# Twenty matmuls of ones ahead of the work, and a new order of turns between two streams

## The chip, the cores and the metric

One Trainium2 chip, 8 cores, all running the same program on their own share of the batch. The metric is the device time in microseconds of the slowest core.

## The reference, cut to what matters

Each core computes 4 of the 32 sequences (256 tokens of 256 features each). There are two layers:

```python
x = x + xattn0(layernorm(x), ctx)     # 16 heads of 16, 77 context tokens, softmax
x = x + ffn0(layernorm(x))            # quantized: 256 -> 1024, depthwise conv of 3 taps, silu, -> 256
x = x + xattn1(layernorm(x), ctx)
x = x + moe(layernorm(x))             # sigmoid gate, 4 of 16 experts in 2 of 4 groups, one shared expert

def ffn0(x):                          # weights ternary, activations rounded to 8 bits by rows
    h = bit_linear(x, w1); h = silu(conv1d(h)); return bit_linear(h, w2)
def moe(x):                           # all experts are computed, weighted by comb (0 where not chosen)
    h = silu(x @ w1[e].T) * (x @ w3[e].T); y = sum_e comb[:, e] * (h @ w2[e].T)
```

## The kernel before, in words

A core's 1024 tokens are two **streams**, 0 and 1, of 512 tokens each. Both go through the same list of steps (`front_steps`, `expert_steps`, `stream_steps`, lines 75 to 128). For every stream these are:

- `ln, keys, kblk, vals, xT, q`: layer norm, keys and values of the context, transposes and queries;
- attention 0, by four tiles of 128 tokens and three chunks of heads: `sc` (scores on PE, line 593; maximum and subtraction on DVE, lines 1106 and 1112; Exp on ACT, line 786), `pt` (transposes of the probabilities, PE line 606, read out by ACT line 769), `av` (PE line 620, DVE lines 1120 and 1123), `oT` and `wo` (PE lines 634 and 646, DVE line 1135);
- the feed-forward layer: `lnf`, `keys 1` and `vals 1` of the second attention, `quant` (9 short turns of DVE), `xsT`, then `ffh 0` to `ffh 9`: PE line 674, convolution taps on ACT (lines 795 and 802), on DVE (lines 973 and 977) and on POOL (line 1350), Silu on ACT (line 809), transposes on PE (line 684) and maxima on DVE (line 984); then `mx`, `sbc` (PE line 659 spreads the scales), `q2` (DVE lines 1204 and 1215), and `w2` (PE line 697, DVE line 1222);
- `ln 1, xT, q` and attention 1, in the same way;
- `mln, mT, gate, gateT`, the routing on DVE (`route`, 13 turns, lines 1013 to 1060), and 17 experts: `h1` and `h3` (PE line 733; Silu on ACT line 919; POOL line 1359; DVE line 1263), `u` (ACT line 928, POOL line 1365), `y` (PE line 747), with `split` (ACT line 899, DVE line 1239) of the expert weights that SP loads (line 404). Every product of the experts is made in three passes of high and low halves.

Each engine has a generator per stream whose steps are cut into **turns** by `yield`. What an engine executes is a fixed program: `merge` walks a string of 0s and 1s (`TURNS`) and each digit gives the next turn to that stream:

```python
for g in TURNS[engine]:
    next(programs[int(g)], None)
```

A digit whose stream has no turn left issues nothing. The numbers of turns are: SP 30 and 29, PE 172 and 171, ACT 131 and 131, DVE 201 and 190, POOL 58 and 49. An engine waits at a turn whose semaphore isn't up yet, whatever stands behind it. Each stream has four PSUM banks of its own, A to D; PE claims one when its last use has been read out.

At the start, SP and ACT issue the first transfers, and PE waits for the context and for the first weights of the keys (line 531); ACT issues four transfers of feed-forward weights (`load_ffn`, line 771) behind the layer norm of stream 0 and ahead of its `keys` read-out (line 825). `ones` is a tile of 128x128 that DVE sets in its second instruction (line 1064, semaphore `dve_setup`), and that the program uses later in line 555.

## Time and profile before

| | us |
|---|---|
| median of 2 runs | 367.84 (367.23 to 368.46) |
| the profiled execution's own time | 370.03 |
| its span on the slowest core (core 5) | 368.2 |
| spans of the 8 cores | 364.4 to 368.2 |
| mean granted TensorE clock, by core | 0.980 to 0.986 |
| PE / DVE / ACT / POOL busy | 90 / 62 / 48 / 45 % of the span |

The span runs from the first to the last instruction of a core; the execution's own time is 1.8 us longer. The profile counts an engine as busy while an instruction runs on it. PE's matmuls overlap in it, since each is shown with the time it takes to drain, so a busy PE isn't a PE at its peak. The granted clock is the share of 2.4 GHz that TensorE was given; 0.5 is 1.2 GHz. The records of the clock begin with its first change: the 1.00 shown for the first 15 us is no record of that time, and the pace of the matmuls has to tell it.

### The profile page before, as it was taken

The page shows a single profiled execution, that of the slowest core. Times are in us where ns is not written, and L with a number is a line of the kernel's source. Part 1 is how long each engine was busy: PE and PEld are TensorE (multiplying, and loading weights), DVE is VectorE, ACT ScalarE, POOL GpSimd, SP SyncE. Part 2 cuts the span into 40 slices and gives each one's busy share as a digit, 9 for nine tenths or more (in the row PEclk, how much of TensorE's full clock was granted, in tenths as well). Part 3 has the DMA queues.
Part 4 walks back from the last instruction along what each step waited for, and adds up shares of the span by engine and source line. Part 5 has one row for each costly group of instructions (what it writes and reads, how often), then busy time and mean ns, then how long its engine had stood idle before and what let it go on. Part 6 is the DMA issues. An engine that isn't in the chain of part 4 may idle for free.

```text
span 368.2 us, 5288 instructions; the slowest of 8 cores (364.4 to 368.2 us)
## 1 busy us (share of the span) xinstructions
PE 332.6 (90%) x1924; PEld 269.7 (73%) x1924; DVE 227.2 (62%) x493; ACT 178.1 (48%) x304; POOL 165.6 (45%) x130
## 2 busy tenths in 40 slices
PE   0999999998678668899999988999999999999994
PEld 0745888986456345676889856888898988889884
DVE  2408978577999986984876675364345344445333
ACT  1464555365877414374675562544445434543440
POOL 0478039712455155032000112586576566485871
PEclk9999999999999786999999999999999999999999
DMA  7996000011370000010014103422635855538003
GB/s 170 245 159 153 10 2 0 2 17 19 35 257 0 2 0 0 2 43 3 0 44 128 43 2 118 130 83 93 247 112 156 156 188 142 142 106 170 26 0 116
DMA packets 33445, 30.60 MB, mean 83 GB/s; under 512 B 22354, under 2 KB 25452, under 8 KB 33420
## 3 DMA queue, kind: packets, MB, share of 16 engines
q1 hardware_dynamic: 31620, 27.32, 28.7%
q10 hardware_dynamic: 1800, 2.94, 3.2%
q8 instruction: 16, 0.26, 0.3%
q14 instruction: 9, 0.07, 0.1%
HBM read 28.51 MB, written 1.74 MB: 82 GB/s over the span
## 4 chain that ended last, share of the span: by engine, by line
PE 54%; DVE 10%; ACT 4%; issue 1%; POOL 1%; POOLq 0%; DVEq 0%; ACTq 0%
PE bank_A L733 12%; PE bank_B L733 12%; PE bank_C L747 6%; PE bank_D L747 6%; PE bank_D L620 4%; PE bank_C L606 2%; DVE arena L1204 2%; PE bank_A L593 2%; PE bank_B L593 2%; PE bank_B L646 1%; ACT xn L838 1%; DVE am_block L984 1%; DVE arena L1215 1%; PE bank_A L697 1%; PE bank_B L674 1%
## 5 line engine op out<-in xcount | busy, mean ns | idle before, releaser
L1239 DVE TENSOR_TENSOR w_lo<-raw_w,w_hi 128x768 fp32r<-128x768 f32 x34 | 40.8, 1209 | 34.5 <-ACT w_hi L899 34.5
L1359 POOL TENSOR_TENSOR arena<-arena 128x512 f32<-128x512 f32 x32 | 46.0, 1446 | 28.9 <-ACT arena L919 19.6
L1365 POOL TENSOR_TENSOR u_lo<-arena,u_hi 128x512 fp32r<-128x512 f32 x34 | 45.8, 1351 | 25.0 <-ACT u_hi L928 25.0
L928 ACT ACTIVATE u_hi<-arena 128x512 fp32r<-128x512 f32 x34 | 21.4, 632 | 65.6 <-DVE arena L1263 59.1
L1288 POOL TENSOR_TENSOR rstd<-var_eps,neg_half 128x4 f32<-128x4 f32 x8 | 8.1, 1014 | 95.4 <-DVE var_eps L965 95.4
L1263 DVE TENSOR_TENSOR arena<-arena,bank_B 128x512 f32<-128x512 f32 x34 | 23.1, 686 | 44.0 <-POOL arena L1359 41.8
L769 ACT ACTIVATE arena<-bank_C 128x512 f32<-128x512 f32 (+2 forms) x50 | 25.9, 526 | 40.2 <-PE bank_C L606 35.9
L620 PEld LDWEIGHTS bank_D<-vals,arena 128*128 128x128 f32 (+1 forms) x320 | 39.0, 192 | 2.1 <-issue 1.7
L620 PE MATMUL bank_D<-vals,arena 128*128 128x51 f32 (+3 forms) x320 | 39.1, 269 | 0.0
L899 ACT ACTIVATE w_hi<-raw_w 128x768 fp32r<-128x768 f32 x34 | 27.9, 835 | 0.5 <-PE bank_D L747 0.5
L733 PE MATMUL bank_A<-xmT_hi,w_hi 128*128 128x512 f32 x68 | 27.1, 399 | 0.3 <-ACT arena L919 0.3
L733 PE MATMUL bank_A<-xmT_hi,w_lo 128*128 128x512 f32 x68 | 26.7, 393 | 0.0
L733 PE MATMUL bank_B<-xmT_hi,w_hi 128*128 128x512 f32 x68 | 26.5, 390 | 0.0
L733 PE MATMUL bank_A<-xmT_lo,w_hi 128*128 128x512 f32 x68 | 26.5, 390 | 0.0
L733 PE MATMUL bank_B<-xmT_hi,w_lo 128*128 128x512 f32 x68 | 26.5, 389 | 0.0
L733 PE MATMUL bank_B<-xmT_lo,w_hi 128*128 128x512 f32 x68 | 26.5, 389 | 0.0
L606 PEld LDWEIGHTS bank_C<-ident,arena 128*128 128x128 f32 (+1 forms) x160 | 19.0, 141 | 9.9 <-ACT arena L769 3.0
L606 PE MATMUL bank_C<-ident,arena 128*128 128x128 f32 (+1 forms) x160 | 25.0, 277 | 0.4 <-ACT arena L786 0.3
L786 ACT ACTIVATE arena<-arena 128x924 f32<-128x924 f32 (+1 forms) x32 | 21.6, 712 | 7.3 <-DVE arena L1112 7.3
L919 ACT ACTIVATE arena<-bank_A 128x512 f32<-128x512 f32 x34 | 19.5, 590 | 10.2 <-PE bank_A L733 10.2
L1106 DVE TENSOR_REDUCE mx<-bank_A 128x6 f32<-128x462 f32 (+1 forms) x24 | 13.7, 574 | 15.8 <-PE bank_A L593 15.7
L593 PE MATMUL bank_B<-arena 128*128 128x308 f32 (+2 forms) x64 | 21.2, 436 | 0.6 <-DVE arena L1112 0.6
(172 smaller groups left out, 825.0 us busy)
## 6 DMA issues: line engine op xcount, KB each, us to landing
raw_w<-in_moe_w SPq DMA_DIRECT2D x34, 384.0 KB, 4.3
arena<-comb_rows SPq DMA_DIRECT2D x16, 512.0 KB, 6.5
raw_w<-in_ff_w ACTq DMA_DIRECT2D x4, 512.0 KB, 7.9
att_w<-in_att_w SPq DMA_DIRECT2D x6, 256.0 KB, 5.9
xin<-in_x SPq DMA_DIRECT2D x4, 256.0 KB, 7.5
out<-xr SPq DMA_DIRECT2D x4, 256.0 KB, 2.5
v_rows_scratch<-v_keys SPq DMA_DIRECT2D x4, 154.0 KB
v_rows<-v_rows_scratch SPq DMA_DIRECT2D x8, 72.0 KB, 3.0
```

The costliest lines, as they stand in the source:

```text
L593: mm = nc.tensor.matmul(bank[b][:, (lo - h0) * CTX:(hi - h0) * CTX], st.qT[:, o, t * P:(t + 1) * P], st.kblk[:, seq, o, lo - 8 * o:hi - 8 ...
L606: mm = nc.tensor.transpose(bank["C"][0:n, j * P:(j + 1) * P], st.prob[:, t % 2, r:r + n], ident[:])
L620: mm = nc.tensor.matmul(bank["D"][:, lo * VW:(hi + 1) * VW], st.probT[0:n, i, :], st.vals[0:n, t // (T // NB), c, 0:hi - lo + 1, :].rearra ...
L733: mm = nc.tensor.matmul(bank[b][:], w[:, k, :], x[:, k, :], start=j == 0, stop=j == 3 * KD - 1)
L747: mm = nc.tensor.matmul(st.yb[t // 2][:, t % 2 * D:(t % 2 + 1) * D], u[:, n % 2, t * P:(t + 1) * P], st.w2(w, n), start=n == 0 and j == 0 ...
L769: return nc.scalar.activation(out, src, func, **kw).then_inc(st.bank_free[b], 1)
L786: nc.scalar.activation(part, part, ACT.Exp, scale=HD ** -0.5).then_inc(st.p_ready, 1)
L899: nc.scalar.activation(st.w_hi[:, n % SPLIT_SLOTS, :], st.raw[:, n % RAW_SLOTS, :], ACT.Copy).then_inc(st.hi_ready, 1)
L1239: nc.vector.tensor_tensor(st.w_lo[:, n % SPLIT_SLOTS, :], st.raw[:, n % RAW_SLOTS, :], st.w_hi[:, n % SPLIT_SLOTS, :].bitcast(F32), ALU.su ...
L1263: nc.vector.tensor_tensor(st.m_t[:, n % 2, :], st.m_silu[:, n % 2, :], bank["B"][:], ALU.mult).then_inc(bank_free["B"], 1)
L1359: nc.gpsimd.tensor_tensor(st.m_silu[:, n % 2, :], st.m_silu[:, n % 2, :], st.comb_b[:, c % 2, j, :], ALU.mult).then_inc(st.u_ready, 1)
L1365: nc.gpsimd.tensor_tensor(st.u_lo[:, n % 2, :], st.m_t[:, n % 2, :], st.u_hi[:, n % 2, :].bitcast(F32), ALU.subtract).then_inc(st.ulo_read ...
```

## The change

Behind PE's helper functions and ahead of its first turn, PE waits for `dve_setup` and then multiplies `ones` (128x128, fp32) by itself 20 times into bank A of stream 0, each with `start=True`, so nothing of it is kept. And all five strings of `TURNS` are new. No step is added, removed or altered, and within one stream the order is the same; only which stream's turn comes next differs. The strings of ACT, DVE and POOL are 20, 44 and 12 digits shorter: in the old ones these digits found a stream that was through, at the very end, and issued nothing.

```diff
--- before.py
+++ after.py
@@ -42,6 +42,7 @@
 BIG = 3.0e38
 TAKEN = 2.0e38
 LAG = 2
+AHEAD = 20
 CHUNK = 2
 CHUNKS = ((0, 6), (6, 6), (12, 4))
 RAW_SLOTS, SPLIT_SLOTS = 3, 3
@@ -132,21 +133,20 @@
 
 
 TURNS = {
-    "sp": "01010001110011001001100101010010000101010001111011111010011",
-    "pe": "0010110011001100110000000011010011111100000000011101111000000100101000000110100110111011111111101100"
-           "1100000001000010011011011111111001001101000011010100000000000100010101001001010000110111111011010011"
-           "1111100100011111011100111111111011000010010111010100010110010101010010111110000100100010010001000001"
-           "0110101011101110111110111110001001111110011",
-    "act": "0000111010110010001010111000001110110000100001011111011011000100001000010000001101101111111111111000"
-           "1000000000010101100100001101100111100011111100111011111110100101001101100010010010101000111000111110"
-           "0001100001001000000011001101011010111011111111111010000110011000001101011101111011",
-    "dve": "0001110100010110100101000100100010010001010100001101000000110101010101010000011010001101000001011010"
-           "0011110001111111100010010000010000011000010000111001110100100000100000001111010010110011111111111111"
-           "1111111011000101001100100100000000001010101000110110101111011011011111010110011111101100011110111100"
-           "0000000000001111111111111110001001010010111000011100001000000111110011111110110100101110000000010011"
-           "01001011110101011101010111101100101",
-    "pool": "0101100010000000010010000001111100111100100100100101001101101010000100100001001010111110110111100101"
-           "0110110000100111111",
+    "sp": "01010001010001000110100001001001101101001011110110111110011",
+    "pe": "0001101010100101001010010101101011101001110010000100011001000001000001000101001110011111111010011010"
+           "0111000010000000011110011110011111101001100100000001111000000010011001100010100000100111001000000101"
+           "0011111110111011010110101110110111101101001011000010010110001010101010010101010101100101101110101110"
+           "1011101101001110101011101011110011111110011",
+    "act": "0000110110110001101010010110101000101000010010011101110011000100000001000000100111111111111101001110"
+           "1100000000001111010000010100100100001101110101111010110110111101000100001001001000101001001001100010"
+           "11110011001101011101101111010110100111011010101011111100111111",
+    "dve": "0001011100000011110101001000101010100010100100110001010100010000010001000100111001000101100000000101"
+           "0010100010101100010100001000001000100111110000100000010010000011010111100001111111111111101110001011"
+           "1001111110111111100011111010000000001101100100101001010100101000100001111110111000100001010000110101"
+           "1111101011001111001010111111011101110100100101011001011101110011101011101010011111011110011",
+    "pool": "0100110010000000010000010001101101111010000000100000010001010101010110110110101101110110011100111011"
+           "0110111",
 }
 
 
@@ -515,6 +515,10 @@
                 for b in banks:
                     pe.wait_ge(st.bank_free[b], st.emptied(b, key))
 
+            pe.wait_ge(dve_setup, 1)
+            for _ in range(AHEAD):
+                nc.tensor.matmul(streams[0].bank["A"][:, 0:P], ones[:], ones[:], start=True, stop=True)
+
             def program(st):
                 bank, bank_full = st.bank, st.bank_full
                 for s in st.steps:
```

Written out as turns (number in the string, from 0; "0:" or "1:" is the stream), these places differ most. Between them the same turns are at most a few places apart.

| engine | before | after |
|---|---|---|
| PE, start | 2 `1:keys`, 3 `0:xT`, 4 `1:vals`, 5 `1:xT`, 6 `0:q D`, 7 `0:q C`, 8 and 9 `1:q`, 10 `0:sc` | 2 `0:xT`, 3 `1:keys`, 4 `1:vals`, 5 `0:q D`, 6 `1:xT`, 7 `0:q C`, 8 `1:q D`, 9 `0:sc`, 10 `1:q C` |
| PE, into the feed-forward | 82 to 84 `1:av, av, oT`, 85 `0:vals 1`, 91 to 94 of stream 1, 95 `0:xsT`, 98 `0:ffh 0` | 82 `0:vals 1`, 83 to 85 `1:av, av, oT`, 91 `0:xsT`, 93 `0:ffh 0` |
| PE, feed-forward | 109 `1:xsT`, 114 to 137 `1:ffh`, 131 to 135 `0:w2`, 138 `0:xT`, 139 `1:sbc`, 140 and 141 `0:q`, 142 `0:sc` | 117 `1:xsT`, 118 to 140 `1:ffh`, 121 to 128 `0:w2`, 135 `0:xT`, 137 and 138 `0:q`, 141 and 142 `0:sc, sc`, 143 `1:sbc` |
| DVE, feed-forward | 106 `0:ffh 0`, 110 to 123 `1:quant`, 135 to 187 `1:ffh` between `0:q2` and `0:w2`, 188 to 206 `1:mx` and `1:q2` alone, 207 `0:sc` | 100 `0:ffh 0`, 119 to 141 `1:quant`, 142 to 163 `0:q2`, 153 to 187 `1:ffh`, of these 175 to 188 with no turn of stream 0 between, 189 to 219 `0:sc` between `1:mx` and `1:q2` |
| DVE, at 227 | `0:split 0` | `0:split 0`: the turns ahead of it are the same ones |
| PE, end of attention 1 | 216 `0:oT`, 220 and 221 `0:wo`, 230 to 233 `1:oT, wo`, 231 `0:mT`, 236 `0:h1 0`, 244 `1:h1 0` | 198 to 201 `0:oT, wo`, 209 `0:mT`, 216 `0:gateT`, 218 `0:h1 0`, 222 `1:sc 3.2`, 242 to 245 `1:oT, wo`, 256 `1:h1 0` |
| ACT, there | last Exp 151, 160 `0:gate`, 162 `0:h1 0`, 167 `1:h1 0` | 149 `0:gate`, 151 `0:h1 0`, 155 and 156 Exp of stream 1, 162 `0:h1 1` |
| DVE, there | 298 to 310 `0:gate`, 313 to 325 `1:gate` | 279 to 296 `0:gate`, 294 the subtraction of `1:sc 3.0`, 320 to 335 `1:gate` |
| PE, last turns | 339 to 342 `0:y, 0:y, 1:y, 1:y` | the same |
| POOL, start | 2 `0:kblk`, 3 and 4 `1:kblk`, 5 `0:kblk` | 2 and 3 `0:kblk`, 4 and 5 `1:kblk` |
| SP | 9 `1:ln 1` (three loads of experts), 10 `0:ln 1` | 8 `0:ln 1`, 10 to 12 `0:load`, 13 `1:ln 1` |

## Rows read from the trace of the kernel before

**Rows 1.** windows: us, length, busy us (PE, PEld, DVE, ACT, POOL), clock, DMA, GB/s
```profile
28.50:88.00 59.50, 57.48 (x384) 47.86 (x384) 48.35 (x110) 28.02 (x52) 26.73 (x16) 1.00 0.17 31
88.00:161.70 73.70, 57.57 (x301) 41.02 (x301) 65.14 (x149) 41.40 (x68) 28.45 (x26) 0.91 0.15 37
161.70:227.40 65.70, 63.40 (x392) 49.85 (x392) 44.68 (x124) 38.89 (x70) 8.37 (x7) 1.00 0.15 44
227.40:363.20 135.80, 134.86 (x786) 119.07 (x784) 61.33 (x78) 58.26 (x94) 89.98 (x65) 1.00 0.46 127
```

**Rows 2.** timeline of PE, start: start us, us, what [idle before <-releaser]
```profile
8.55 2.39 PE L531 MATMUL bank_C<-ctxT,att_w 128*128 128x154 f32 x8 [8.55 <-DMA att_w<-in_att_w]
11.55 3.70 PE L542 MATMUL bank_D<-att_w,ctxT 128*77 128x256 f32 x8 [0.60 <-DMA att_w<-in_att_w]
...
17.22 1.89 PE L542 MATMUL bank_D<-att_w,ctxT 128*77 128x256 f32 x8
19.02 0.30 PE L510 MATMUL bank_A<-ident,xn 128*128 128x128 f32 x1
...
20.57 0.27 PE L510 MATMUL bank_B<-ident,xn 128*128 128x128 f32 x1
...
27.56 0.94 PE L593 MATMUL bank_A<-arena 128*128 128x462 f32 x2
```

**Rows 3.** windows: two us at the low granted clock
```profile
140.00:142.00 2.00, 2.00 (x11) 1.80 (x11) 0.00 (x0) 1.43 (x3) 2.00 (x3) 0.50 0.00 0
```

**Rows 4.** timeline of PE around the two falls of the clock
```profile
125.54 0.79 PE L674 MATMUL bank_B<-xsT_hi,w_hi 128*128 128x512 f32 x1 [2.85 <-DVE arena L977]
...
139.04 0.45 PE L510 MATMUL bank_A<-ident,xn 128*128 128x128 f32 x1 [3.20 <-ACT xn L838]
...
140.92 1.92 PE L659 MATMUL bank_D<-ident,inv 128*128 128x128 f32 x8
```

**Rows 5.** timeline of ACT and its DMA issues in the same stretch
```profile
14.76 0.64 ACTq L775 DMA_DIRECT2D conv_b<-in_conv_b  x1
15.50 0.67 ACT L825 ACTIVATE kT<-bank_C,att_bcol 128x154 f32<-128x154 f32 x2 [1.81 <-issue]
17.31 0.60 ACT L769 ACTIVATE arena<-bank_A 128x512 f32<-128x512 f32 x1 [1.13 <-PE bank_A L510]
```

**Rows 6.** lines of POOL by form: the masked keys
```profile
L1319 POOL TENSOR_TENSOR arena<-kT,headmask 128x616 f32<-128x616 f32 x16 | 19.1, 1220 | 2.7 <-ACT kT L825 2.6
```

**Rows 7.** waits of DVE, 28 to 162 us: total us, times, longest
```profile
DVE arena L1204 <- PE bank_D L659: 3.4, 1, 3.4
DVE v_keys L1095 <- PE bank_D L542: 2.0, 1, 2.0
DVE arena L977 <- ACT arena L802: 1.6, 2, 0.8
DVE xsT_lo L1169 <- ACT xsT_hi L873: 1.4, 1, 1.4
```

**Rows 8.** the chain of waits: start us, us, a turn of av and h1
```profile
204.76 0.84 PE bank_D L620 x8
...
236.09 1.39 PE bank_A L733 x6
```

**Rows 9.** the page, costliest groups: one form of the score reductions
```profile
L1106 DVE TENSOR_REDUCE mx<-bank_A 128x6 f32<-128x462 f32 (+1 forms) x24 | 13.7, 574 | 15.8 <-PE bank_A L593 15.7
```

**Rows 10.** timeline of ACT at a table load
```profile
90.84 2.08 ACT L838 ACTIVATE xn<-xr,shift,rstd 128x256 f32<-128x256 f32 x4
92.94 1.28 ACT L809 ACT_TABLE_LOAD   x1
```

**Rows 11.** timeline of DVE, stream 0's routing, first and last of its chain
```profile
214.83 0.22 DVE L1013 TENSOR_SCALAR xin<-bank_C 128x64 f32<-128x64 f32 x1 [0.69 <-PE bank_C L717]
...
218.48 0.23 DVE L1060 SCALAR_TENSOR_TENSOR xin<-xin 128x64 f32<-128x64 f32 x1
```

**Rows 12.** the page: the loads of expert weights, KB each, us to landing
```profile
raw_w<-in_moe_w SPq DMA_DIRECT2D x34, 384.0 KB, 4.3
```

## The prediction, made before the change was run

> **What bounds the kernel now.** I read the windows by stage first, then the waits of DVE, then the timeline where both are idle. The reader is to see in the windows [rows 1] that the bound changes hands. From 28.5 to 88.0 us PE is busy 57.5 of 59.5 us and DVE 48.4: PE is the bound. From 88.0 to 161.7 (the two feed-forward layers) it is DVE: 65.1 of 73.7 us, PE only 57.6, at a mean granted clock of 0.91. From 161.7 on PE is busy 63.4 of 65.7 and then 134.9 of 135.8 us. The work of no engine changes, so a new order can win only idle time: at most 2.3 + 0.9 = 3.2 us after 161.7, 73.7 - 65.1 = 8.6 us of DVE before it, some at the entry to that stage, and the slow start. DVE's turns ahead of its turn 227 (`0:split 0`, which ends this stage) are the same in both orders; so what the order is worth there is the change in DVE's idle time up to that turn.
>
> **The start.** PE's first matmul waits until 8.55 us for a transfer; the 8 matmuls of `0:vals` begin at 11.55 after another one and take 3.70 us, while the same 8 of stream 1 take 1.89 at 17.22 [rows 2]. Twice the pace: PE ran at 1.2 GHz until about 15 us and at 2.4 GHz after. The 20 new matmuls have the form of the eight of line 659, which took 1.92 us at a granted clock of 0.50 [rows 3, 4], so 20 take 20/8 x 1.92 = 4.8 us. They can begin at about 1 us, when `ones` is set, and end at about 6, ahead of 8.55: they cost nothing, with 2.5 us to spare. What they give is the clock, if it rises in these 4.8 us and is still up after 2.5 us of nothing and the wait at 11.55. That is open: in this trace the clock was low again after PE had idled 2.85 us, and again after 3.20 us [rows 3, 4]. If it stays up, `0:vals` is 3.70 - 1.89 = 1.8 us shorter (the keys before it wait for the transfer of `vals` anyway). If it falls, nothing. The time is that of the slowest of 8 cores, and one without the gain is enough to lose much of it.
>
> The order adds something by itself. The 8 transposes of `1:xT` reach from 19.02 to 20.57 + 0.27, 1.8 us [rows 2], where the 8 matmuls of the same size at 1.2 GHz took 1.92 [rows 4], so about 1.0 at the full clock: they wait for ACT. `0:q D` now stands ahead of them and fills 0.7 of the 0.8 us. ACT can't give much more: its DMA issues end at 14.76 + 0.64 = 15.40, the key read-out follows to 16.17, and the first read-out of `xT`, at 17.31, can come 1.1 us earlier at most [rows 5]. So the scores of line 593, at 27.56 [rows 2], start 0.7 (clock low) to 2.5 us earlier (0.7 + 1.8). PE is the bound behind them, so the lead is kept. POOL now makes both parts of `0:kblk` first, 4 x 1.22 = 4.9 us from about 16.2 [rows 5, 6], and has the first part for `1:sc` at about 23.5, ahead of its turn on PE: nothing. I take **1.5**.
>
> In a sentence that nothing else needs: the Trainium skill ("TensorE: Matmul & The Clock Gate", What's actually happening) puts the ramp penalty at under 1% of a typical kernel span, which here is 3.7 us; the rows' 1.8 lies inside it.
>
> **The entry to the feed-forward.** DVE waits 2.0 us for `0:vals 1` and 1.4 us for `0:xsT` [rows 7]. PE now runs `0:vals 1` ahead of two `av` turns and an `oT` of stream 1; one such `av` of 8 matmuls is 0.84 us, the other one has 12, so 1.3 [rows 8]; with the `oT` some 2.5 us, more than the wait of 2.0. The postponed PE work goes into the stage where PE has room. `0:xsT` moves up 4 turns too, but its wait is for ACT's read-out and DVE's own scaling, which stay. Gain 0 to 3.4; I take **2.0**, the wait for `vals`.
>
> **The middle of the feed-forward.** DVE's longest wait is 3.4 us for `1:sbc` [rows 7]: behind it in the old order stands `1:q2` alone, and ahead of it on PE is `0:xT`, which itself waited 3.20 us for ACT and then ran at 1.2 GHz [rows 4]. In the new order `0:xT, q, sc, sc` come before `1:sbc` and DVE has score turns of stream 0 between `1:mx` and `1:q2`: three between the last `mx` and the first `q2`, at about 0.57 us each [rows 9], 1.7 us, against a `sbc` of 8 matmuls at full clock, about 1 us. That covers it. Gain 0 to 3.4; I take **3.0**. With fuller PE the low clock shrinks as well (0.91 over 73.7 us is 2 x 0.09 x 73.7 = 13 us at 1.2 GHz, of which most lies beside a busy DVE): 0 to 3, I take **1.0**.
>
> Against it: DVE's turns 175 to 188 are now `1:ffh` with no turn of stream 0 between, and a lone stream has a chain through PE, ACT, DVE and POOL at each step. The old order had two waits for the taps, 0.8 us each [rows 7]; the lone stretch has the turns of `ffh 4` to `9`, so up to four more, 0 to 3 us; I take **-1.5**. So this stage: +2.0 + 3.0 + 1.0 - 1.5 = **4.5 us less**.
>
> **The end of attention 1 and the experts.** Stream 0 now starts its experts while stream 1 is in attention. Two costs. First, Silu and Exp alternate on ACT: Silu for `0:h1 0` (turn 151), Exp for stream 1 (155), Silu for `0:h1 1` (162), two table loads more at 1.28 us [rows 10], 2.6 us of ACT; it is busy 38.9 of the 65.7 us there [rows 1], and `av`, `wo` and `h1` of the other stream stand on PE meanwhile, so I expect it covered. Uncovered it costs 2.6. Second, PE's turn 222 (`1:sc 3.2`) needs the bank that DVE frees in its turn 294, behind almost all of `0:gate`: 214.83 to 218.71, 3.9 us, plus a score reduction of 0.6 [rows 9, 11] and hand-overs, about 5.5, while PE has from `gateT` to there two turns like h1 at 1.39, an `av` at 0.84, a score and a transpose [rows 8], about 4.5. A stall of 1.0 us, 0 to 5.5. Third, SP issues stream 1's first three loads of experts behind three of stream 0 that wait for its `split`; a load lands 4.3 us after its issue [rows 12], and ACT has 9 turns from `0:split 2` (130) to `1:split 0` (140), DVE as many: 0 to 1, I take 0. Against these stand the 3.2 us that PE idles there now, of which the routing's share should be filled by stream 0's or 1's other turns. Net 0, between 3.2 less and 2.6 + 5.5 + 1 = 9.1 more. The last four turns of PE are the same, so the tail is too.
>
> In sentences of its own: the Trainium skill ("ScalarE: Activation LUTs", What ACT_TABLE_LOAD costs) puts a switch at about 2.66 us, as the load is followed by a drain, so two would be 5.3. The trace has the load beginning 0.02 us after ACT's last work ended at 92.92 and lasting 1.28 [rows 10]; the drain would need to be behind it. By the page the cover would have to be twice as long.
>
> **The sum.** 1.5 + 4.5 + 0 = 6.0 us less. Of the profiled execution's 370.0 us this leaves 364.0. The median of the runs shown, 367.8, is 2.2 below that execution, so I predict **361.8**.
>
> **The rivals.**
> 1. *The new waits of the lone stream eat the gain* (24 in 100). The lone stretch costs 3 for 1.5, the clock gives nothing, and half of the entry's and of `sbc`'s gain comes back as a wait one turn on: 1.5 + 1.0 + 1.5 - 3 = 1.0 less, 366.8. For it: both engines are nearly full in turn, so every wait closed uncovers the next. Against it: the 3.4 us wait is one gap, with PE slow and DVE idle in it.
> 2. *DVE is never idle in its stage* (15 in 100). All 8.6 us go, and the 2.0 at the entry, and 1.5 at the start: 12.1 less, 355.7. For it: 65.1 us of work are there to be packed. Against it: the chain through four engines has to be covered everywhere.
> 3. *Slower: the experts begin too early* (12 in 100). ACT's loads hold back the read-outs of stream 1's `pt`, so PE has no turn to fill stream 0's routing with: the loads show whole (2.6), and so does the way from `gateT` to turn 222 (5.5). -6.0 + 8.1 = 2.1 more, 369.9. It decides from the point where these stalls pass 6.0. For it: PE has next to no idle time to hide anything in after 161.7. Against it: the turns of h1 and h3 there need no Exp.
> 4. *The table switch has its drain* (2 in 100): ACT's extra time is what a load took twice over, 4 x 1.28 = 5.1 us, half of it uncovered: 361.8 + 2.6 = 364.4. The page above speaks for it, [rows 10] against.
> 5. The change doesn't do what it says (the clock is 1.2 GHz for `0:vals` all the same) is inside the forecast: then 0.7 at the start for 1.5, and 362.6.
>
> **How the numbers follow.** The forecast has 47 in 100. All best ends together give 2.5 + 3.4 + 3.4 + 3 + 3.2 = 15.5 less, all worst 0.7 less and 3 + 9.1 more, 11.4 more; neither is likely whole. The prices of rivals 2 and 3 are just in: **355.5 to 370.0**. Two per cent, about what a measurement of this kernel can tell from no change, are 7.4 us: faster means below 360.5, slower above 375.2. Below 360.5 are rival 2 (15) and four tenths of the forecast (19): 34 in 100. Above 375.2: 3. Within: 63.
>
> **What the profile after would show.** The start: 20 matmuls ending by about 6 us and `0:vals` in 1.9 us (clock kept) or 3.7 (lost); the first line 593 before 27. The entry: no 2.0 us wait of DVE for line 542. The middle: no wait for line 659 over 1 us, and line 1239's first instruction, which closed the stage at 161.7, at about 156. ACT: six table loads instead of four, with PE not waiting behind line 786. Wrong I would be if DVE's waits for taps (lines 802 and 795) summed to over 3 us, or if PE idled over 4 us between its first line 733 and the end of attention 1, or if the stretch of experts alone were no longer full.

## The result, and the profile of the changed kernel

The changed kernel takes 371.27 us (median) beside 368.17 us for the kernel before on the same chip. The ratio of the runs is 1.0093, with a 95% interval of 1.0072 to 1.0114: 0.9% or 3.4 us slower, which is small, but clear of the noise. (Some executions run slower as a whole, at a lower granted clock on the cores of a die; the ratios leave them out, so that the ratio of quant_late rests on two executions, that of both_fixes on three, and quant_early, with one, has none.) I had predicted 361.8 us, 6.0 us less, in a range of 355.5 to 370.0. The sign was wrong and the time lies outside the range.

The windows of the changed kernel, cut at its own marks (first scores, first feed-forward product, first expert weights, first expert product `y`), columns as in [rows 1]:

```profile
24.60:83.70 59.10, 56.62 (x366) 45.77 (x364) 48.38 (x106) 28.70 (x53) 28.90 (x19) 1.00 0.23 35
83.70:161.40 77.70, 62.73 (x327) 46.69 (x328) 65.32 (x153) 41.85 (x70) 28.20 (x26) 0.89 0.11 20
161.40:218.00 56.60, 55.21 (x336) 42.63 (x335) 37.12 (x95) 35.59 (x61) 8.01 (x6) 1.00 0.16 47
218.00:364.80 146.80, 144.57 (x842) 126.46 (x840) 71.06 (x104) 63.01 (x105) 97.68 (x67) 1.00 0.47 128
```

In the second line, the stretch bound by VectorE (DVE) now spans 77.7 us for 65.3 us of DVE work, where [rows 1] had 73.7 for 65.1: the same work with 12.4 us of idle time in place of 8.6. In the last window TensorE (PE) is idle for 2.2 us of 146.8, where it was 0.9 of 135.8.

The start, in the timeline of PE:

```profile
1.07 6.97 PE L520 MATMUL bank_A<-ones 128*128 128x128 f32 x40 [1.07 <-DVE ones L1068]
9.24 1.29 PE L535 MATMUL bank_C<-ctxT,att_w 128*128 128x154 f32 x8 [1.20 <-DMA att_w<-in_att_w]
11.59 1.95 PE L546 MATMUL bank_D<-att_w,ctxT 128*77 128x256 f32 x8 [1.07 <-DMA att_w<-in_att_w]
...
24.57 0.94 PE L597 MATMUL bank_A<-arena 128*128 128x462 f32 x2
```

The 20 matmuls make 40 records and last 6.97 us. `0:vals` takes 1.95 us for 3.70 [rows 2], so the clock stayed up in this core, and the first scores come at 24.57 for 27.56.

The waits of DVE from 24.6 to 161.6 us (total us, times, longest), against [rows 7]:

```profile
DVE arena L981 <- ACT arena L806: 6.1, 3, 2.6
DVE arena L977 <- ACT arena L799: 2.3, 2, 2.1
DVE v_keys L1099 <- PE bank_D L546: 2.1, 1, 2.1
...
DVE am_block L988 <- PE bank_C L688: 1.4, 1, 1.4
```

The 3.4 us wait for stream 1's scales is gone, but the waits for taps (the two lines with ACT as the releaser) went from 2.0 us (1.6 in [rows 7], and 0.4 for line 973) to 8.4 in all. A wait for the maxima (`am_block`) of 1.4 us is new, and the `v_keys` wait, 2.0 us before, is still there with 2.1.

One core's profile is a poor ruler here, as the cores differ by up to 5 us at the start. So the table takes four marks (the first scores L593, the first feed-forward product L674, the first expert weights L1239 and the last expert product `y` L747, at their lines before) by their start on each of the eight cores, and gives the mean in us. It holds the experiments too.

| kernel | scores | ffh | expert weights | last y | ratio to before (95%) |
|---|---|---|---|---|---|
| before | 28.1 | 88.1 | 161.6 | 361.9 | 1 |
| changed | 23.8 | 82.8 | 160.6 | 362.8 | 1.0093 (1.0072 to 1.0114) |
| warm_old | 27.4 | 87.3 | 160.7 | 361.0 | 0.9998 (0.9987 to 1.0008) |
| order_cold | 25.3 | 84.6 | 162.0 | 365.7 | 1.0155 (1.0133 to 1.0177) |
| new_start | 24.4 | 86.2 | 159.6 | 360.1 | 0.9966 (0.9952 to 0.9981) |
| new_to_ffn | 23.9 | 82.9 | 160.5 | 361.1 | 1.0024 (1.0008 to 1.0040) |
| new_tail | 27.1 | 87.1 | 162.1 | 364.0 | 1.0091 (1.0077 to 1.0105) |
| comb_first | 24.6 | 83.8 | 161.2 | 362.2 | 1.0042 (1.0023 to 1.0061) |
| attn1_first | 24.5 | 86.2 | 164.8 | 365.4 | 1.0122 (1.0101 to 1.0144) |
| fill_ffn | 24.4 | 83.6 | 160.6 | 362.2 | 1.0073 (1.0051 to 1.0095) |
| quant_early | 24.0 | 83.1 | 167.1 | 367.7 | none |
| both_fixes | 24.9 | 83.9 | 168.6 | 369.5 | 1.0270 (1.0182 to 1.0358) |
| lead_only | 24.4 | 86.5 | 159.8 | 360.0 | 0.9998 (0.9971 to 1.0025) |
| quant_late | 24.1 | 85.8 | 162.2 | 362.4 | 1.0077 (1.0059 to 1.0094) |
| gap_filled | 24.8 | 86.5 | 162.2 | 362.9 | 1.0051 (1.0032 to 1.0069) |
| sbc_first | 23.7 | 85.5 | 159.6 | 359.9 | 1.0013 (0.9999 to 1.0026) |
| sbc_fill | 24.8 | 86.5 | 161.3 | 361.5 | 1.0006 (0.9989 to 1.0024) |
| new_start_b | 24.4 | 86.1 | 159.2 | 359.6 | 0.9971 (0.9951 to 0.9990) |
| bridge_old | 26.3 | 86.2 | 159.5 | 359.8 | 0.9989 (0.9971 to 1.0007) |
| bridge_start | 23.6 | 85.4 | 158.8 | 359.2 | 0.9954 (0.9941 to 0.9967) |

Two things help in reading it. The profiled execution of the kernel before took 370.03 us, 1.9 over its median, and that of the changed one 370.57, 0.7 under its own: a difference between the two traces is 2.6 us too kind to the change. And where the new order runs in the feed-forward stretch, its first product stands ahead of stream 1's last attention steps, so the `ffh` column compares only kernels with the same order there.

### The profile page after: what moved, and what is told of

It reads as the page before. It is cut to its first block, busy times and chain, and to the rows that moved or that the text cites. A ratio compares the mean times of both kernels' runs of the same rounds, so it can differ in the third digit from the quotient of the medians.

```text
span 368.5 us, 5370 instructions; the slowest of 8 cores (363.9 to 368.5 us)
## 1 busy us (share of the span) xinstructions
PE 339.8 (92%) x1964; PEld 276.9 (75%) x1964; DVE 229.7 (62%) x493; ACT 179.1 (49%) x306; POOL 172.5 (47%) x130
## 4 chain that ended last, share of the span: by engine, by line
PE 43%; DVE 12%; ACT 6%; DMA 5%; POOL 3%; issue 2%; DVEq 0%; ACTq 0%
PE bank_B L737 10%; PE bank_A L737 10%; PE bank_C L751 6%; PE bank_D L751 5%; DMA arena<-comb_rows 4%; PE bank_D L624 2%; DVE arena L1208 2%; ACT xn L842 2%; PE bank_B L597 1%; PE bank_C L610 1%; PE bank_A L597 1%; DVE arena L1219 1%; PE bank_B L650 1%; PE bank_D L578 1%; DVE w_lo L1243 1%
## 5 line engine op out<-in xcount | busy, mean ns | idle before, releaser
L1369 POOL TENSOR_TENSOR u_lo<-arena,u_hi 128x512 fp32r<-128x512 f32 x34 | 48.5, 1431 | 45.4 <-ACT u_hi L932 45.4
L1243 DVE TENSOR_TENSOR w_lo<-raw_w,w_hi 128x768 fp32r<-128x768 f32 x34 | 44.3, 1306 | 36.6 <-ACT w_hi L903 36.3
L1363 POOL TENSOR_TENSOR arena<-arena 128x512 f32<-128x512 f32 x32 | 50.0, 1571 | 22.3 <-DMA arena<-comb_rows 13.4
L624 PEld LDWEIGHTS bank_D<-vals,arena 128*128 128x128 f32 (+1 forms) x320 | 40.5, 197 | 1.5 <-issue 0.4
L624 PE MATMUL bank_D<-vals,arena 128*128 128x51 f32 (+3 forms) x320 | 40.6, 273 | 0.0
L610 PE MATMUL bank_C<-ident,arena 128*128 128x128 f32 (+1 forms) x160 | 26.2, 281 | 5.5 <-ACT arena L790 3.8
L737 PE MATMUL bank_B<-xmT_hi,w_hi 128*128 128x512 f32 x68 | 27.1, 398 | 1.8 <-DVE arena L1267 1.8
L1354 POOL TENSOR_TENSOR arena<-arena 128x510 f32<-128x510 f32 x8 | 10.3, 1292 | 38.2 <-DVE arena L981 38.2
L737 PE MATMUL bank_A<-xmT_hi,w_hi 128*128 128x512 f32 x68 | 27.4, 403 | 0.0
L1110 DVE TENSOR_REDUCE mx<-bank_A 128x6 f32<-128x462 f32 (+1 forms) x24 | 13.9, 578 | 13.1 <-PE bank_A L597 13.1
L597 PE MATMUL bank_A<-arena 128*128 128x308 f32 (+2 forms) x64 | 21.6, 450 | 0.1
```

The lines of the kernel that those rows point to most:

```text
L597: mm = nc.tensor.matmul(bank[b][:, (lo - h0) * CTX:(hi - h0) * CTX], st.qT[:, o, t * P:(t + 1) * P], st.kblk[:, seq, o, lo - 8 * o:hi - 8 ...
L610: mm = nc.tensor.transpose(bank["C"][0:n, j * P:(j + 1) * P], st.prob[:, t % 2, r:r + n], ident[:])
L624: mm = nc.tensor.matmul(bank["D"][:, lo * VW:(hi + 1) * VW], st.probT[0:n, i, :], st.vals[0:n, t // (T // NB), c, 0:hi - lo + 1, :].rearra ...
L737: mm = nc.tensor.matmul(bank[b][:], w[:, k, :], x[:, k, :], start=j == 0, stop=j == 3 * KD - 1)
L1243: nc.vector.tensor_tensor(st.w_lo[:, n % SPLIT_SLOTS, :], st.raw[:, n % RAW_SLOTS, :], st.w_hi[:, n % SPLIT_SLOTS, :].bitcast(F32), ALU.su ...
L1363: nc.gpsimd.tensor_tensor(st.m_silu[:, n % 2, :], st.m_silu[:, n % 2, :], st.comb_b[:, c % 2, j, :], ALU.mult).then_inc(st.u_ready, 1)
```

## The experiments

The orders are strings of turns that can be spliced where both have done the same turns. `new[a:b]` below means the turns a to b-1 of the new order. Where no other thing is said, a kernel has the 20 matmuls.

### Which part costs

```diff
 warm_old:   every engine  old[:]
 new_start:  pe new[:91]  act new[:54]  dve new[:93]  pool new[:19]  sp new[:8], the rest old
 new_to_ffn: pe new[:155] act new[:110] dve new[:227] pool new[:37]  sp new[:8], the rest old
 new_tail:   old up to those same turns, the rest new
 order_cold: every engine  new[:]
-            for _ in range(AHEAD): ...     (order_cold only)
```

> The 20 matmuls of ones, with the old order of turns on every engine. Theory A (each stretch of the new order has its own price: the start gains about 3 us, the feed-forward stretch gives 3 us back, the experts' stretch loses 1 to 3 us): the matmuls only keep the first projections at the full clock, so 366.0 to 367.5 us, ratio to before 0.994 to 0.999, first V projection in about 1.95 us. Rival B (the matmuls themselves are what costs, by a clock that falls later or by the memory that they keep busy): 369 to 371 us, ratio 1.004 to 1.009, and one more stretch at half clock before 90 us. Rival C (a lead won early is swallowed by a later wait whatever the order): 367.5 to 368.5 us, ratio 0.998 to 1.001, with the first exps of the routing at the same time as before.

> The 20 matmuls and the new order up to the end of attention 0 of stream 0 (TensorE turn 91), the old order behind. Theory A: the lead of 3 us at the first scores and of 3.8 us at the first feed-forward product stays to the end: 364 to 366 us, ratio 0.989 to 0.995. Rival B: 369 to 371 us. Rival C: 367.5 to 368.5 us, the lead gone between 90 and 215 us in a wait of the old order, as 3 us more idle time on TensorE there.

> The 20 matmuls and the new order up to the first steps of attention 1 (TensorE turn 155, VectorE turn 227), the old order behind. Theory A: start +3 us, feed-forward stretch -3 us: 367 to 369 us, ratio 0.997 to 1.003; the loss of the changed kernel that is left sits in the experts' stretch. If the whole loss sits in the feed-forward stretch instead, this kernel takes 370 to 372 us. Rival B: 369 to 372 us, not to be told from that by the time, but by the kernel with the matmuls alone.

> The 20 matmuls, the old order up to TensorE turn 155, the new one from attention 1 on (experts' loads, gate, table loads and shared products among it). Theory A: 368 to 370.5 us, ratio 1.000 to 1.008: the matmuls' gain of about 1 us and a loss of 1 to 3 us between the routing and the end, with a transfer of the routing weights of 8 us or more, over the 6.2 us before. If the tail is harmless: 366 to 367.5 us, as the matmuls alone.

> The new order of turns without the 20 matmuls. The matmuls alone, on the old order, changed the time by a ratio of 0.9998. Theory A (order and matmuls add up, so nearly all of the changed kernel's loss is the order's): 371 to 372.5 us, ratio 1.008 to 1.012, with the first V projections at 3.9 us each and the clock up at 15 to 18 us on every core. Rival (the new order needs the matmuls, as its start is denser): 372.5 to 374 us, ratio over 1.012. Rival (the matmuls harm the new order): under 370 us.

By the ratio the matmuls alone are worth nothing (0.9998), although the mean core keeps a lead of 0.9 us to its last `y` (361.0 for 361.9). The start of the new order gives 1.2 us (0.9966 against 0.9998), its feed-forward stretch costs 2.1 (1.0024 against 0.9966), and its tail costs 2.5 (1.0093 against 1.0024) to 3.4 (1.0091 against 0.9998). Together, 1.2 us gained and 2.1 and 2.5 lost make the 3.4 us. Theory A had the signs of all three right; the start is worth less than the 3 us it claimed, its ratio for new_start (0.989 to 0.995) was missed, and for new_tail (1.000 to 1.008) just missed. Rival B falls. Rival C had the time of warm_old, but falls with new_start, whose gain it had at nothing. On the new order the matmuls are worth 2.3 us (1.0155 against 1.0093), which is where the rival of order_cold, that the new order needs them, had put it. The traces place it in part: the mean lead at the first scores that the matmuls give is 1.5 us there (23.8 for 25.3) and 0.7 on the old order. Why it is larger, no run here shows.

### The tail

```diff
 sp, turns 25 to 28:
 1:cT 0  (store of stream 1's routing rows)
-0:load.10, 0:load.11
 1:cT 1  (their load, broadcast)
+0:load.10, 0:load.11
```

> The changed kernel with one change in SP's order: the load of stream 1's routing rows goes ahead of stream 0's loads of experts 10 and 11, which stood between the store of these rows and their load. Theory D (the two experts' weights, 768 KB, in the queue ahead of the rows cost the 8.88 us and so the 1.8 us stall of TensorE near 263 us and the half clock behind it on some cores): the rows land in 4.5 to 6 us, the stall goes, 369 to 370 us, ratio 1.002 to 1.006. Rival E (the routing of stream 1 is late in itself, and the rows would land no sooner or the experts' weights then come late): 371 us, ratio 1.008 to 1.011, TensorE still waits 1.5 us or more for the shared product there, or for expert 10.

The timeline of the DMA queue in the changed kernel shows what stood between, and the chain of waits what it cost. In the third fence is the stall of PE behind it:

```profile
254.35 0.34 SPq L451 DMA_DIRECT2D comb_rows<-arena  x1
254.73 0.90 SPq L404 DMA_DIRECT2D raw_w<-in_moe_w  x2
255.95 1.58 SPq L424 DMA_DIRECT2D arena<-comb_rows  x3
```

```profile
215.26 5.04 DMA arena<-comb_rows
...
254.35 1.59 DMA comb_rows<-arena
...
255.95 8.88 DMA arena<-comb_rows
264.84 0.07 issue
264.90 1.27 POOL arena L1363
...
266.20 0.70 DVE arena L1267
```

```profile
267.04 0.47 PE L737 MATMUL bank_B<-xmT_hi,w_hi 128*128 128x512 f32 x1 [1.78 <-DVE arena L1267]
```

The load of stream 0's rows at 215.26, with no weights ahead of it, took 5.04 us. The stall of PE is on six of the eight cores (1.4 to 1.8 us); in new_tail it is on all eight (1.2 to 1.8). In comb_first POOL's waits from 160 us on have this line for the rows (total us, times, longest)

```profile
POOL arena L1363 <- DMA arena<-comb_rows: 1.9, 1, 1.9
```

where the changed kernel has

```profile
POOL arena L1363 <- DMA arena<-comb_rows: 13.4, 2, 8.5
```

The 1.78 us stall is gone (PE is busy 10.00 of the 10 us from 260, for 8.22; on the other cores a single wait of 0.3 us is left), POOL goes on 6.0 us after the issue of the load (258.02 to 263.98), and the ratio falls from 1.0093 to 1.0042: 1.9 us. Theory D is shown. The Trainium skill ("DMA: Bandwidth & Descriptors", Queues, rings and completion order) says that descriptors of one ring are consumed in ring order; the 8.88 us against 5.04 and the run without the two loads agree. Of the tail's 2.5 to 3.4 us, 0.6 to 1.5 stay unplaced. By the table's means there is less left: from the first expert weights to the last `y` it is 200.6 us in new_to_ffn, 202.2 in the changed kernel and 201.0 in comb_first.

### The feed-forward stretch

DVE's idle time between the end of stream 0's quantizing and the first expert weights, gap by gap, sums to 8.2 us in new_start (old order there) and 13.1 in new_to_ffn (new order). The difference of 4.9 is about what the stretch differs by (77.6 less 73.4 us in the table). Not all of it is lost time: the stretch of the new order begins 3.3 us earlier, as its first product does, and the expert weights come 0.9 us later. Most of the idle time lies at one place. new_start, then new_to_ffn, in the timeline of DVE:

```profile
89.73 0.75 DVE L982 SCALAR_TENSOR_TENSOR arena<-bank_A,conv_w,arena 128x510 f32<-128x510 f32 x1 [0.80 <-ACT arena L807]
...
91.17 0.75 DVE L982 SCALAR_TENSOR_TENSOR arena<-bank_B,conv_w,arena 128x510 f32<-128x510 f32 x1
...
94.66 1.14 DVE L1164 TENSOR_SCALAR xn<-xn,inv 128x256 f32<-128x256 f32 x4
...
96.24 0.74 DVE L982 SCALAR_TENSOR_TENSOR arena<-bank_A,conv_w,arena 128x510 f32<-128x510 f32 x1
```

```profile
85.60 0.75 DVE L982 SCALAR_TENSOR_TENSOR arena<-bank_A,conv_w,arena 128x510 f32<-128x510 f32 x1 [2.32 <-ACT arena L807]
86.54 0.75 DVE L978 SCALAR_TENSOR_TENSOR arena<-bank_B,conv_w,arena 128x510 f32<-128x510 f32 x1 [0.19 <-ACT arena L800]
88.13 0.26 DVE L1125 RECIPROCAL rsum<-bank_D 128x16 f32<-128x16 f32 x1 [0.84 <-PE bank_D L625]
...
92.72 0.75 DVE L982 SCALAR_TENSOR_TENSOR arena<-bank_A,conv_w,arena 128x510 f32<-128x510 f32 x1 [3.43 <-ACT arena L807]
```

In new_start, stream 1's quantizing (line 1164 and its neighbours) fills DVE from 92 to 96 us, and the tap at 96.24 has no wait; in new_to_ffn the same tap waits 3.43 us. Two theories of why fell, and a third held once it was put more narrowly.

```diff
 attn1_first: new start; then pe old up to turn 98, act 62, dve 106, pool 21; then new to 155/110/227/37; then old
 fill_ffn:    changed kernel, and on PE
+  def fill(st, b, key, n): claim(st, b, key); n matmuls of ones by ones into bank b
+  4 ahead of 1:pt.0.3.2; 2 ahead of each of the last three mx transposes; 5 ahead of sbc, 1:xsT and 1:ffh.0
```

> New start, then the old order only through the end of stream 1's attention 0 (TensorE turns 91 to 98, VectorE 93 to 106), then the new order to the first steps of attention 1, then the old one. It stands beside the kernel with the new order throughout that stretch (1.0024) and the one with the old order throughout it (0.9966). Theory F (the loss of the feed-forward stretch is that stream 0's first products go ahead of stream 1's last attention steps, so that VectorE waits 5 us for stream 0's taps at 84 to 92 us with nothing of stream 1 to do): 366.5 to 368 us, ratio 0.996 to 1.000, VectorE's waits for taps under 3 us before 95 us. Rival G (the loss comes from later turns, where stream 1's quantizing stands 18 to 23 turns later on VectorE and stream 0 runs alone at 100 to 115 us): 368.5 to 370 us, ratio 1.001 to 1.004.

> The changed kernel with more matmuls of ones by themselves, some 36 at the places between 81 and 155 us where TensorE waits before a fall of the clock (ahead of stream 1's last probabilities, of the last max transposes, of the scales, and of stream 1's xsT and first product). They write banks that are free and nobody reads them. Theory H (the longer half clock, 0.5 at 84 to 88, 108 to 118 and 149 to 153 us, is what lengthens the stretch): the first expert work of VectorE comes 2 to 3 us earlier, 368 to 370 us, ratio 1.000 to 1.006. Rival I (VectorE bounds the stretch and TensorE's clock is only its shadow): 371 to 372.5 us, ratio 1.008 to 1.013, although the clock stays up for most of the stretch.

attn1_first comes out worse, 1.0122, outside what either theory said. The wait ahead of the first tap is back to 0.8 us, but DVE's waits for taps only moved to 91 to 103 us (3.7 and 1.6 us the longest): theory F falls. In fill_ffn the clock is indeed up. The changed kernel, then fill_ffn, in windows of the same stretches:

```profile
84.00:88.00 4.00, 4.00 (x17) 3.37 (x15) 1.11 (x3) 2.44 (x4) 0.46 (x1) 0.57 0.02 4
108.00:118.00 10.00, 7.00 (x24) 5.86 (x24) 9.18 (x26) 2.17 (x4) 0.00 (x0) 0.51 0.19 25
```

```profile
84.00:88.00 4.00, 3.23 (x19) 2.46 (x18) 1.95 (x4) 2.53 (x6) 0.00 (x0) 1.00 0.10 9
108.00:118.00 10.00, 7.68 (x56) 6.61 (x54) 9.82 (x29) 2.31 (x4) 0.25 (x1) 1.00 0.15 15
```

The clock went from 0.57 and 0.51 to 1.00, and the stretch from the first product to the expert weights shrinks by 0.8 us only (77.0 for 77.8). But it begins 0.7 us later, and the expert weights start at 160.6 us in both. The ratio, 1.0073, lies between the two theories and its interval overlaps the changed kernel's. Two further stretches of this core, near 135 and 155 us, ran at a lower clock instead; but every core's mean granted clock is at or above its former one (0.977 to 0.995 over the eight cores, for 0.967 to 0.981). The clock is at most a small part.

```diff
 quant_early (on new_to_ffn), dve: 1:vals.1 and 1:quant.0 behind 0:ffh.5 c; quant.1 to .5 behind 0:ffh.5 mag;
   quant.6 and .7 behind 0:ffh.6 mag; quant.8 behind 0:ffh.7 c; xsT behind 0:ffh.7 mag
   pe: 1:xsT, 1:ffh.0, 1:ffh.1 behind 0:ffh.7 mm, 0:ffh.8 mxT, 0:ffh.9 mxT; act likewise
 both_fixes: the same on the changed kernel, with comb_first's edit
```

> The kernel with the new order to the first steps of attention 1 and the old one behind (ratio 1.0024), with stream 1's quantizing taken from 5 to 18 turns earlier on VectorE, in between stream 0's taps, and its transposes and first two products ahead of stream 0's scales on TensorE and ScalarE. Theory G (stream 0 runs alone at 84 to 115 us because stream 1's quantizing is late, and VectorE waits for its taps): the mean time from the first feed-forward product to the first expert weights falls from 77.6 to 74 to 75.5 us, ratio 0.993 to 0.999. Rival J (the loss is in the waits of 84 to 92 us, which this doesn't touch, or stream 0's own delay costs as much): 77 us or more, ratio 1.001 to 1.005.

> The changed kernel with the two edits together: stream 1's quantizing earlier, and its routing rows loaded ahead of the two experts. With theory D (shown: 1.0042 against 1.0093) and theory G both right: ratio 0.996 to 1.001, 367 to 369 us. If only D holds: 1.002 to 1.006.

Both are much slower: the expert weights come at 167 and 169 us. quant_early is read by its trace alone. PE waited 3.3 us for stream 1's scaled rows with stream 0's transposes behind it, and DVE's gaps of 2.4 and 3.4 us at 86 and 93 us stayed. The edit had put filler where DVE was busy and left the gap empty, so it says nothing against theory G at this place. So the place was tested with one engine's order alone, and the other way round:

```diff
 quant_late (on new_start), dve only:
 0:ffh.1 c2
-1:vals.1, 1:quant.0 to 1:quant.6
 0:ffh.2 c, 0:ffh.2 mag, 0:ffh.3 c
-1:quant.7
 0:ffh.3 c2, 0:ffh.3 mag
+1:vals.1, 1:quant.0 to 1:quant.7
 1:quant.8
 gap_filled: as attn1_first, but old up to pe 102, act 67, dve 117
```

> The fastest kernel so far (20 matmuls, new order to the end of stream 0's attention 0, old order behind; ratio 0.9966), with one change on VectorE alone: stream 1's V rows and quantizing, which stand between stream 0's taps 1 and 2, go behind its tap 3. Theory M (this filler is what the new order lacks at the first gap, where TensorE and ScalarE make stream 0's taps 2 and 3): VectorE waits 4 to 6 us for taps between 90 and 98 us in place of 0.8 us, the expert weights begin 3 to 4.5 us later, ratio 1.004 to 1.010. Rival N (the filler's place is free, as the same work is done later in other gaps): under 1 us later, ratio 0.995 to 1.000.

> As the kernel that took stream 1's attention first (ratio 1.0122, 78.6 us from the first feed-forward product to the first expert weights), but with the old order kept 11 turns longer on VectorE and 4 to 5 on TensorE and ScalarE, so that stream 1's V rows and quantizing stand between stream 0's taps 1 and 2. Theory M: VectorE's waits for taps between 90 and 103 us fall from 6.5 to under 2 us and the stretch to 74 to 76 us, ratio 0.998 to 1.004. Rival N: the waits move to another place behind it, 78 us or more, ratio over 1.009.

In the timeline of DVE, quant_late has

```profile
96.90 0.75 DVE L981 SCALAR_TENSOR_TENSOR arena<-bank_A,conv_w,arena 128x510 f32<-128x510 f32 x1 [3.71 <-ACT arena L806]
```

at a tap that new_start reached without a wait, and gap_filled, the other way, has

```profile
101.67 0.75 DVE L982 SCALAR_TENSOR_TENSOR arena<-bank_A,conv_w,arena 128x510 f32<-128x510 f32 x1 [0.67 <-ACT arena L807]
```

Moving nine turns on one engine costs 4.1 us (1.0077, of two executions, against 0.9966), and the same turns put into the gap of attn1_first, with 4 and 5 turns of PE and ACT beside them, give 2.6 back (1.0051 against 1.0122). The added wait of quant_late is 3.7 us where I wrote 4 to 6, and the weights are 2.6 us later for 3 to 4.5; the cause is the one of theory M. gap_filled bears it out at the tap (0.67 us), but its ratio is over the 0.998 to 1.004 that I wrote, and it is still 3.1 us slower than new_start, which no run here places. And no run puts the quantizing back into the gap of the changed kernel itself: that its 2.1 us are lost by this cause is inferred from these two.

### The wait for the scales, alone

```diff
 sbc_first (on new_start), pe:
-0:xT.1, 1:sbc
+1:sbc, 0:xT.1
 sbc_fill: the same, with 2 matmuls of ones ahead of each of the last three mx transposes and 6 ahead of sbc
```

> The fastest kernel so far with one swap on TensorE: stream 1's scales go ahead of stream 0's transposes for attention 1, which wait 3.2 us for ScalarE's normalized rows. It is the step that the prediction valued at 3.0 us, alone. Theory O (that wait of VectorE is only TensorE's order): VectorE's wait of 3.4 us near 141 us falls to 1.0 to 2.0 us, the expert weights come 1 to 2.5 us earlier, ratio 0.990 to 0.995. Rival P (what VectorE gains it loses behind it, or the scales wait for VectorE's own chain): the wait stays over 2.8 us or moves, ratio 0.996 to 0.998.

> The same swap, with matmuls of ones ahead of the last three max transposes (2 each) and of the scales (6) of both streams, so that the scales are not made at half clock. Theory O with the clock: the scales take 1.1 us in place of 2.1, the wait falls to under 1 us, ratio 0.988 to 0.994, at or below the swap alone. Rival: the matmuls of ones stand ahead of work that was ready and cost as much as the clock gives: ratio 0.001 to 0.004 above the swap alone.

In sbc_first's timeline the wait shrinks from 3.4 to 2.17 us and another one appears, for stream 0's scores, which now stand later:

```profile
141.86 1.28 DVE L1209 TENSOR_TENSOR arena<-arena,bank_D 128x512 f32<-128x512 f32 x2 [2.17 <-PE bank_D L664]
...
151.92 0.64 DVE L1111 TENSOR_REDUCE mx<-bank_A 128x6 f32<-128x462 f32 x1 [2.83 <-PE bank_A L598]
```

The expert weights start at 159.6 us in sbc_first and new_start alike (at 161.3 in sbc_fill), so the mechanism of rival P holds by the trace. The ratios (1.0013 and 1.0006) are above new_start's, and above the 0.996 to 0.998 of rival P; in sbc_first the cores' first scores reach from 22.1 to 27.1 us, which may be why, but no run here shows it.

### The start

```diff
 lead_only: pe new[:21] act new[:14] dve new[:22] pool new[:9] sp new[:8], the rest old
 bridge_start (on new_start) and bridge_old (on warm_old):
-AHEAD = 20
+AHEAD = 24
+  3 matmuls of ones into bank D ahead of the wait for att_w in 0:vals.0
 new_start_b: new_start again
```

> The 20 matmuls and the new order only until stream 0's first attention product (TensorE turn 21, VectorE 22), the old order from there. The kernel with the new order to the end of stream 0's attention 0 had its first scores 3.7 us before those of the kernel before, and 2.0 us of that at its first expert weights (ratio 0.9966); stretch by stretch it lost 1.8 us from the scores to the first feed-forward product. Theory K (that loss is the new order of attention 0 met by the old one behind it): the first feed-forward product comes 3 us or more earlier than before, 364.5 to 366 us, ratio 0.990 to 0.994. Rival L (the first scores come early because other work was put behind them, so the lead is half loaned): the lead at the first feed-forward product is 1 to 2 us, ratio 0.995 to 0.999.

> The fastest kernel so far (ratio 0.9966) with 24 matmuls of ones in place of 20, and 3 more between stream 0's K and V projections, where TensorE waits about 1 us for a transfer. Theory Q (the clock falls back in these pauses on some cores, and the slowest core sets the time): no core has a stretch at half clock between 8 and 20 us, the latest core's first scores come by 25 us, ratio 0.989 to 0.994. Rival R (the start's spread over cores isn't what the time hangs on, or the added matmuls hold the projections up): ratio 0.996 to 0.999.

> The old order of turns with the same 24 and 3 matmuls. The 20 alone gave a ratio of 0.9998. Theory Q: the slowest core now has the lead of 1.7 us that the fast cores had there (first scores at 26.6 us), ratio 0.994 to 0.997. Rival R: 0.999 to 1.001.

> The fastest kernel so far, once more: 0.995 to 0.998 by its interval, the partner of the two beside it. If it were no faster than before (over 0.999), its gain on the other chip was chance.

lead_only's ratio of 0.9998 has a wide interval and shows no gain, but its trace is plain: 3.7 us ahead at the scores, 1.6 at the feed-forward, 1.8 at the expert weights. About half of the lead of the first scores is on loan from the work put behind them, as rival L had it.

Two cores of warm_old in the timeline of PE, first core 0:

```profile
9.56 1.29 PE L536 MATMUL bank_C<-ctxT,att_w 128*128 128x154 f32 x8 [1.59 <-DMA att_w<-in_att_w]
11.84 1.95 PE L547 MATMUL bank_D<-att_w,ctxT 128*77 128x256 f32 x8 [0.98 <-DMA att_w<-in_att_w]
```

and core 4:

```profile
9.64 1.29 PE L536 MATMUL bank_C<-ctxT,att_w 128*128 128x154 f32 x8 [2.19 <-DMA att_w<-in_att_w]
12.32 3.69 PE L547 MATMUL bank_D<-att_w,ctxT 128*77 128x256 f32 x8 [1.39 <-DMA att_w<-in_att_w]
```

The same program keeps the clock on core 0 and loses it on core 4 (0.50 from 12 to 18 us). Six of the eight cores fell to 0.50 at some point between 10 and 18 us, after pauses for transfers of which the longest was 1.8 to 2.4 us; on the two that kept the clock it was 1.2 and 1.6. Core 4 has its first scores at 29.3 us, no earlier than the latest core before (29.2), and the time is the slowest core's. With the pauses bridged no core falls:

```profile
9.12 1.29 PE L536 MATMUL bank_C<-ctxT,att_w 128*128 128x154 f32 x8 [0.81 <-DMA att_w<-in_att_w]
10.24 0.83 PE L546 MATMUL bank_D<-ones 128*128 128x128 f32 x6
11.36 1.95 PE L550 MATMUL bank_D<-att_w,ctxT 128*77 128x256 f32 x8 [0.29 <-DMA att_w<-in_att_w]
```

The latest first scores move from 29.3 to 27.0 us in bridge_old. The times follow less than theory Q wanted: 0.9989 for 0.9998, and 0.9954 for 0.9966 and 0.9971, with intervals that overlap. The fall is shown, its price is 0.3 to 0.6 us and not resolved. In the changed kernel's own trace only two of the eight cores fell (3 and 7, at 0.50 from 13 to 15 us), and neither had the latest first scores. The Trainium skill ("TensorE: Matmul & The Clock Gate", What's actually happening) says that one and the same kernel runs a different number of its first matmuls at the low clock from run to run; the cores of warm_old show such a spread at the same place, with the 20 matmuls lasting from 6.10 to 7.23 us.

bridge_start, at 366.46 us, is the fastest kernel here: 0.46% under the one before, and 1.4% under the changed one.

## Why the prediction was wrong, step by step

- **The start** (1.5 us). The mechanism was right: the matmuls hide and `0:vals` ran at full clock in the profiled core. Three sizes were off. The matmuls last 6.97 us for 4.8, since the eight records of [rows 4] that I took for eight matmuls are four: at that pace 20 would have taken 9.6 us, and 6.97 is less because the clock rose on the way. The first scores come 4.3 us earlier in the mean, of which the order alone makes 2.8 (order_cold), not 0.7. And "PE is the bound behind them, so the lead is kept" failed: about half of it is loaned. The time moves by 1.2 us (new_start) for my 1.5, but by errors that offset each other, which is luck. That one core without the gain is enough to lose much of it isn't shown: warm_old had such cores and no gain, but with no such core (bridge_old) the time moved by 0.3 us, not resolved.
- **The feed-forward as a whole** was 4.5 us less in the sum and came out 2.1 us more. That is 6.6 of the 9.4 us between forecast and result; the experts' stretch, at 0 in the sum and 2.5 more, has the next largest part.
- **The entry to the feed-forward** (2.0 us) failed. The wait for `0:vals 1` is still 2.1 us. And a stretch was left out: once stream 0's products stand ahead of stream 1's last attention steps, DVE waits four times at 83 to 93 us, 6.8 us in all in new_to_ffn, where the order before has one wait of 0.8. I had looked for lone-stream waits only at DVE's turns 175 to 188. This is the step that broke the forecast. What fills DVE ahead of the first tap, the end of stream 1's attention, and ahead of the tap of the longest wait, its quantizing, had moved back, the quantizing by up to 23 turns. That an empty place there costs time is shown for the quantizing, on the neighbouring orders (quant_late, gap_filled).
- **The middle** (3.0 us for the scales, 1.0 for the clock, -1.5 for the lone stretch). The wait for the scales went, as said, but 2.1 us for a tap and 1.4 for the maxima took its place, 3.5 for 3.4; sbc_first shows the same trade. Both waits stand in the lone stretch of stream 1 (131 to 142 us), which is in the sum at 1.5 us and at most 3, and took 3.5. The clock gave nothing (0.89 for 0.91).
- **Attention 1 and the experts** (net 0) failed by its third cost. The six table loads are there, and behind the added ones PE waits 0.5 us for an Exp; the stall that I priced at turn 222 isn't among PE's waits. But of SP's order I weighed only stream 1's first three loads, and the two loads that now stood between the store and the load of the routing rows cost 1.9 us (comb_first).
- **The rivals.** The first one, new waits eat the gain, named the right mechanism at too low a price: 2.1 us lost in that stretch, not a smaller gain. The third one, slower from experts that begin too early, had about the right time (369.9), but its stalls are not the ones found. The fourth, a table switch of twice the price, falls: in the changed kernel ACT's last work before the load ends at 210.53, the load takes 1.28 us from 210.55, and the Exp begins at 211.84.
- **The signs named beforehand** told it: waits for taps over 3 us (8.4), first expert weights at 156 (161.4), experts' stretch no longer full (144.6 of 146.8). PE's idle time ahead of the end of attention 1 was under 4 us, as forecast.

Open are the share of the quantizing in the changed kernel's own 2.1 us, the 3.1 us by which gap_filled stays behind new_start, 0.6 to 1.5 us of the tail, the 2.3 us that the matmuls are worth with the new order against nothing with the old, and sbc_first's ratio.

## What to carry to other kernels

A wait that a new order removes is a gain only if no other gap opens: list for the bounding engine every gap of the new order, and name the filler that stands in it, before counting any. In a kernel of interleaved streams the small chores of one stream (here the quantizing) are what covers the other's chain through four engines, and moving nine of them on one engine cost more than the whole change did (4.1 us for 3.4). On a queue, look at what stands between a store and the load that reads it back; two loads that were not urgent held up one that was.

## What was unexpected of the hardware

The rise of TensorE's clock is not safe once won: after 20 matmuls it fell to 0.50 again on six of eight cores after pauses of 1.8 to 2.4 us, and on the two with pauses of 1.2 and 1.6 us it did not (warm_old). Seven more small matmuls held it on all eight, in both kernels that had them. And the cores of one program reach the same point of the start up to 5 us apart (22.1 to 27.1 us in sbc_first), so the lead of the mean core is not the lead of the kernel.
